# Layer one's cross-attention: a maximum and a sum ahead of the last h tile, two transposes moved up, one feed-forward chunk rounded sooner

## The diff under test

Five calls change their place; no instruction is added or removed, and no shape changes. On VectorE, the maximum of unit 2 and the sum and reciprocal of unit 1 go ahead of `h_out(3)`, the h of the second half of the tokens. On TensorE, `cross_turn(1, 1)` goes ahead of `h_ready(3)` and the score group of unit 4, and `norm_turn(6)` goes one `up` group later. On ScalarE, the rounding of the feed-forward weights' third chunk goes from behind `h_out(2)` to the end of the self-attention. On GpSimd, the subtraction for that chunk goes ahead of `norm_std(3)`.

```diff
@@ GpSimd @@
         norm_std(2)
         add_bias(1, 0)
+        do_split("ff0_2")
         norm_std(3)
         add_bias(1, 1)
-        do_split("ff0_2")
@@ TensorE @@
         folded_score(2)
         folded_score(3)
         cross_turn(1, 0)
+        cross_turn(1, 1)
         h_ready(3)
         folded_score(4)
-        cross_turn(1, 1)
         folded_score(5)
         cross_turn(1, 2)
         folded_out(0)
...
-            if n == FT + 4:
+            if n == FT + 5:
                 norm_turn(6)
@@ ScalarE @@
             for i in range(4):
                 if TURNED_BY[k][i] == "act":
                     turned_out(g, i)
+            if k == 0:
+                do_round("ff0_2")
             o_high(g)
...
         h_out(2)
-        do_round("ff0_2", "ff0_3")
+        do_round("ff0_3")
@@ VectorE @@
         b_low(3)
-        h_out(3)
+        cross_max(1, 2)
         cross_sum(1, 1)
         cross_recip(1, 1)
-        cross_max(1, 2)
+        h_out(3)
         for g in range(3, HP):
```

## What the kernel has to compute

```python
h = _ada_ln(x, t, n1_w, n1_b)
x = _attn(h, h, q1, k1, v1, o1_w, o1_b, 16) + x
h = _ada_ln(x, t, n2_w, n2_b)
x = _attn(h, context, q2, k2, v2, o2_w, o2_b, 16) + x   # q = h @ q2, softmax over 64 keys
h = _ada_ln(x, t, n3_w, n3_b)
x = _ff(h, ff_w1, ff_b1, ff_w2, ff_b2) + x               # a * gelu(gate) @ W2
```

## Baseline

| | |
|---|---|
| time, median of 3 runs | 380.05 us (379.25 to 401.14) |
| the profiled execution | 383.71 us, span 381.3 us on its slowest core |
| spans of the eight cores | 374.9 to 381.3 us |
| TensorE matmul busy | 356.9 us, 94% |
| VectorE busy | 284.8 us, 75% |
| ScalarE busy | 239.0 us, 63% |
| GpSimd busy | 203.4 us, 53% |
| chain that ended last | TensorE 71%, VectorE 13%, ScalarE 8%, GpSimd 2% |

### Profiler output for the unedited kernel

The page is one execution under the profiler, slowest core; times in us unless marked ns, Lnnn a source line. Parts: engine busy times, 40 slices in busy tenths (PEclk is TensorE's granted clock), DMA queues, the critical chain, the costliest instruction groups (busy, mean ns, idle before and its releaser), DMA issues.

```text
span 381.3 us, 7050 instructions; the slowest of 8 cores (374.9 to 381.3 us)
## 1 busy us (share of the span) xinstructions
PE 356.9 (94%) x2530; PEld 289.0 (76%) x2530; DVE 284.8 (75%) x626; ACT 239.0 (63%) x566; POOL 203.4 (53%) x296
## 2 busy tenths in 40 slices
PE   4799999999999999999899998989999989988987
PEld 3687777868767777887799998867766657788976
DVE  1856489796788987367887887898888976479472
ACT  1457678484877687247856415449788998443372
POOL 3397603530205983136758729848588852353660
PEclk9689999998999999999999999999999999999999
DMA  6483003333003152003101411300111111240000
GB/s 170 148 286 100 3 0 112 83 112 110 3 1 112 52 191 90 2 33 134 43 0 43 167 56 57 112 2 0 57 42 56 42 58 55 76 147 0 2 0 29
DMA packets 8833, 26.53 MB, mean 70 GB/s; under 512 B 1216, under 2 KB 2528, under 8 KB 8800
## 3 DMA queue, kind: packets, MB, share of 16 engines
q1 hardware_dynamic: 8512, 25.87, 20.7%
q10 hardware_dynamic: 288, 0.21, 0.2%
HBM read 25.82 MB, written 0.26 MB: 68 GB/s over the span
## 4 chain that ended last, share of the span: by engine, by line
PE 71%; DVE 13%; ACT 8%; issue 2%; DMA 2%; POOL 2%; SPq 0%; DVEq 0%; ACTq 0%
PE bank L607 34%; PE bank L729 11%; PE bank L716 11%; PE bank L696 9%; PE bank L943 3%; ACT probs L1305 3%; DMA x<-x_dram 2%; ACT probs L1408 1%; ACT probs L1319 1%; PE bank L919 1%; DVE sums L1939 1%; POOL rstd L478 1%; PE bank L1032 1%; DVE neg_max L1927 1%; DVE stats L1560 1%
## 5 line engine op out<-in xcount | busy, mean ns | idle before, releaser
L1305 ACT ACTIVATE probs<-bank,neg_max 128x512 f32<-128x512 f32 x96 | 65.7, 697 | 12.4 <-DVE neg_max L1804 12.3
L1804 DVE TENSOR_REDUCE neg_max<-bank 128x1 f32<-128x512 f32 x96 | 61.2, 680 | 10.4 <-PE bank L696 10.3
L1312 ACT ACTIVATE probs_t_or_rot<-bank 128x512 f32<-128x512 f32 x72 | 41.8, 605 | 28.8 <-PE bank L716 28.6
L716 PEld LDWEIGHTS bank<-ident,probs 128*128 128x128 f32 x384 | 42.3, 141 | 16.0 <-issue 9.2
L716 PE MATMUL bank<-ident,probs 128*128 128x128 f32 x384 | 52.8, 279 | 1.2 <-ACT probs_t_or_rot L1312 0.7
L729 PE MATMUL bank<-probs_t_or_rot,v_or_q 128*64 128x256 f32 x384 | 46.7, 385 | 0.2
L453 POOL TENSOR_TENSOR qk_or_ff_low<-stage,qk_or_ff_high 128x256 fp32r<-128x256 f32 x54 | 41.2, 795 | 6.5 <-DVE h_low L1596 6.1
L607 PE MATMUL bank<-h_high,qk_or_ff_high 128*128 128x256 f32 (+1 forms) x150 | 38.4, 338 | 3.2 <-ACT h_t L1227 1.7
L1824 DVE TENSOR_SCALAR probs<-probs,recips 128x512 f32<-128x512 f32 x64 | 37.6, 592 | 1.1
L607 PE MATMUL bank<-h_low,qk_or_ff_high 128*128 128x256 f32 (+1 forms) x150 | 36.1, 323 | 1.5 <-DVE h_low L1596 1.5
L729 PEld LDWEIGHTS bank<-probs_t_or_rot,v_or_q 128*64 128x64 f32 x384 | 25.8, 136 | 15.3 <-issue 4.8
(11 more groups left out here) (165 smaller groups left out, 848.2 us busy)
## 6 DMA issues: line engine op xcount, KB each, us to landing
stage<-w_out_dram SPq DMA_DIRECT2D x12, 512.0 KB, 3.5
stage<-w_qk_dram SPq DMA_DIRECT2D x7, 512.0 KB, 4.1
stage<-w_ff_dram SPq DMA_DIRECT2D x6, 512.0 KB, 3.9
stage<-ada_w_dram SPq DMA_DIRECT2D x5, 512.0 KB, 4.5
stage<-w_v_dram SPq DMA_DIRECT2D x4, 512.0 KB, 3.4
stage<-w_xq_dram SPq DMA_DIRECT2D x4, 512.0 KB, 3.2
stage<-ctx_k_dram SPq DMA_DIRECT2D x4, 384.0 KB, 3.4
stage<-ctx_v_dram SPq DMA_DIRECT2D x4, 384.0 KB, 3.3
```

The source lines that it names most:

```text
L716: ins = pe.transpose(bank[TURN_BANKS[i % 2]][:, jt * P:jt * P + P], probs[:, i, jt * P:jt * P + P], ident[:, :])
L1305: act.activation(probs[:, i, :], bank[SCORE_BANKS[i]][:, :], ACT.Exp, bias=neg_max[:, n % 8:n % 8 + 1], scale=1.0, accum_out=sums[:, n % 8 ...
L1312: act.activation(probs_t(nq)[:, i % 2, :, it * P:it * P + P], bank[TURN_BANKS[i % 2]][:, :].rearrange("p (j i) -> p j i", j=JT), ACT.Copy) ...
L1804: dve.tensor_reduce(neg_max[:, n % 8:n % 8 + 1], bank[SCORE_BANKS[i]][:, :], AX.X, ALU.max, negate=True).then_inc(z.neg_max, 1)
```

## Timing with the edit

Change in run time: -0.48%.

The changed kernel took 379.5 us (median of 22 runs, 377.69 to 422.04); the kernel before, run beside it, took 382.41 us (median of 22, 379.25 to 423.48). The ratio is 0.9952 with a 95% interval of 0.9936 to 0.9968: 0.48% faster, or 1.8 us of 380, with an interval of 1.2 to 2.4 us. Two of the changed kernel's runs and eight of the other's (392 us and more) were disturbed ones, which the ratio leaves out; the medians of the rest are 379.3 us (20 runs) and 381.3 us (14 runs).

A forecast was written before the change was run, and what follows sets the result against it. TensorE, 94% busy, was taken to bound the kernel, so only closed idle time counts: 380.05 - 0.9 (cross-attention) - 1.0 (feed-forward) = 378.1 us, with 8 chances in 10 for 376.8 to 379.9.

The forecast's parts named there:

- Feed-forward, about 1.0 us: Feed-forward: a group of twelve matmuls (1.43 us) ahead of the sixth norm's transposes fills most of TensorE's wait, about 1.0 us.
- Cross-attention, 0.9 us: Layer one's cross-attention: earlier maximum and reciprocal on VectorE bring divided tiles sooner; third transpose starts near 182.05, not 182.93; TensorE gains 0.9 us.
- The transpose moved up on TensorE: Layer one's cross-attention: the transpose, now ahead of the h tile, waits about 1.2 us for tile 1; two score groups follow.
- The way to the other side: VectorE ends the h tile 1.5 us later; if slowest-core scores wait and later maxima slide, the kernel takes about 381 us.
- The earlier rounding: Feed-forward weights: rounding and subtraction fall into idle time of ScalarE and GpSimd; worth nothing alone, but clears GpSimd before first division.

## Review

### Where the prediction failed, and what it had right

The prediction was 378.1 us, 1.9 us (0.5%) below a start value of 380.05 us. Measured were 379.5 us, 1.4 us above the forecast, and a ratio of 0.9952 (0.48%, 1.8 us). The main cause of the gain is TensorE's idle time closed in two places: 0.95 us in layer one's cross-attention and 1.41 us in its feed-forward, less 0.35 us given back in front of layer two: 2.0 us. (The mean of the eight cores, 2.2 us, has 0.17 us more from a scatter of the feed-forward's length that the last section tells of.) Behind that TensorE needs 130.0 us in either kernel.

So the gain came out close to the forecast and the time did not. Three terms of the sum failed. The feed-forward was put at 1.0 us and gave 1.41. What the edit costs further on was put at nothing and took 0.35 us. The start value was the middle one of three runs; in 22 runs beside the changed kernel the kernel before has a median of 382.41 us, and of 381.3 us in the 14 that the ratio compares. The first two nearly cancel, and that is luck: the right gain does not vouch for each term.

- **Feed-forward, about 1.0 us: the mis-sized term.** One more group of twelve matmuls (1.43 us) was put ahead of the transposes of norm 6 and was said to fill most of TensorE's wait. It is gained whole. On core 3 before, three groups ended 28.25 us after the first `up` group, and the two pairs of transposes began at 29.58 and 30.20. After, four groups ended and the pairs began at 29.64 and 30.20. VectorE had the two normalised tiles ready at about 29.5 and 30.1 us in both kernels. So the group fills the first wait, runs 0.06 us past it into the second, and the second pair begins when it did before: the stretch fell by 1.41 us (34.75 to 33.34 on that core). The profile's row states the first wait as 1.20 us, since it counts from a modelled end of the matmul before; starts give 1.33 us. The Trainium skill's Perfetto Trace Analysis, section "Tensor Engine Instruction (MATMUL, LD_WEIGHTS)", says that a matmul's reported end is computed from its size plus a read delay, while its reported start is when it begins to fetch its data. This case's rows agree: the twelve matmuls of a group start 0.12 us apart, and each is shown as 0.28 us long.
- **What was not in the sum: 0.35 us given back.** With the feed-forward 1.41 us shorter, VectorE had norm 7's statistics ready 0.75 us before GpSimd ended a weight subtraction (ready at 238.02, rstd at 238.77 on core 0). GpSimd's rotation ran later against VectorE, and VectorE's last h_low took 0.94 instead of 0.41 us beside it. From norm 7's transposes to layer two's scores TensorE took 6.28 instead of 5.93 us. It came with the later transposes of norm 6 alone (6.28 us) and not with the cross-attention's edits alone (5.94 us). With the subtraction moved behind the rotation, GpSimd's rstd was on time again, but three VectorE instructions were then stretched to 0.83 to 0.95 us and the stretch took 6.88 us. So that GpSimd's work sets this stretch is shown; that the overlap alone is what costs is read from the rows.
- **Cross-attention, 0.9 us: 0.95 us measured, the cause right, the last step not.** The reading was that VectorE made an h tile ahead of a maximum and a reciprocal that ScalarE and GpSimd needed, so that TensorE waited twice for divided tiles (0.68 and 1.25 us). With VectorE's order alone changed, the stretch from the first folded weight product to the first output product fell from 15.84 to 14.89 us on the median core, exactly as with all edits. But the forecast let TensorE's own work end the stretch: a wait of 1.2 us, two score groups of 1.6 us each, then a tile that is ready. The wait was 0.91 us and the groups took 1.48 and 1.40 us, so TensorE was there 0.2 us too early and waited for the third division. That division ended 14.43 us after the first folded weight product instead of 15.38, and this is what the stretch gained. That both ways give 0.9 us is luck.
- **The transpose moved up on TensorE: credited as part of the mechanism, worth nothing.** Alone it left the stretch at 15.85 us, with one wait of 2.05 us for the division; on top of VectorE's order it changed nothing. The third division ends at the same time with and without it, and the third transpose starts 0.05 to 0.06 us behind that in every kernel. With VectorE's new order TensorE also waits about 1 us for one of two things, the h tile or the second division, and its own order only names which.
- **The way to the other side: its premise came true and cost nothing.** The h tile was to end 1.5 us later. Its high part on VectorE was written 1.75 us later (11.08 instead of 9.33 us after the first folded weight product, core 0), but TensorE was at the second transposes until 11.39, and the next maximum slid by only 0.35 us.
- **The earlier rounding, put at nothing by itself: 0.08 us alone, nothing on top of the rest.** Nearly right. Alone it let GpSimd end the first division 0.68 us sooner, and TensorE's first wait fell from 0.67 to 0.59 us.

### What to carry to other kernels

When work moves across a wait, ask when the awaited thing arrives: if it arrives at the same moment as before, the gain is the whole length of the moved work, up to the idle time in front of it (1.41 us of 1.43 here). Then follow the engines that had been just in time behind it, GpSimd here, since a faster TensorE and VectorE catch up with their backlog. And where two consecutive waits have one source, repair the order on the engine that causes them; moving the waiter alone only merges the waits (2.05 us in place of 0.68 and 1.25). Look at the weight load too: a transpose that shows no wait of its own started 0.05 us after its tile was divided.

### What the runs showed of the hardware that was not expected

A VectorE subtraction of two tiles of 128x256 takes 0.41 us alone, and up to 0.95 us while GpSimd works on tensors beside it (0.94 us for L1598 beside L507 and, with GpSimd's subtraction moved, beside L453). A VectorE instruction on the same sizes with one of its inputs in a PSUM bank kept its 0.41 us beside GpSimd's L453 (on core 1 of the kernel with GpSimd's subtraction later):

```profile
240.43 0.41 DVE L1759 TENSOR_TENSOR probs_t_or_rot<-bank,rope_cos 128x256 f32<-128x256 f32 x1
```

The Trainium skill's SBUF — State Buffer, section "Who interferes with whom", says that a VectorE instruction with two SBUF inputs contends with a GpSimd instruction that reads SBUF, and that one with at most one SBUF input, outside the two-port performance modes, does not. These rows agree. One SBUF input alone is no safeguard, though: the cast of an h tile took 0.29 us alone and 0.93 us beside GpSimd's first division (L281, 169.58 to 170.63), here on core 3 of the kernel before:

```profile
159.18 0.29 DVE L1591 CAST h_high<-h_t 128x256 fp32r<-128x256 f32 x1
...
169.85 0.93 DVE L1591 CAST h_high<-h_t 128x256 fp32r<-128x256 f32 x1
```

The feed-forward's two lengths (34.8 and 35.05 us before) go with the same doubling. On core 0 of before, where it took 35.05 us, the second h_low of norm 5 took 0.83 us and TensorE's weight load waited 0.23 us for it; on core 3, with 34.75 us, it took 0.41. So it is on every core of all eight kernels: the long length with 0.83 to 0.86 us, the short one with 0.41. Six of eight cores had the long length before and two of eight after, which adds 0.17 us to the mean gain (34.99 to 33.42 us). That is chance as far as the runs tell. The four other kernels with norm 6's transposes in the old place had it on 3, 5, 3 and 5 cores, the two others with them in the new place on 3 and 5. Between cores of the same length the gain of the whole table is 2.05 us (long: 83.73 to 81.68) and 2.1 us (short: 83.49 to 81.39).
